# A two-layer graph kernel on one core: the turn is reordered, and x1 is transposed by VectorE and transfers instead of TensorE

## What was changed

The turn on TensorE becomes Y(m), V(m), S(m), T(m+2), Q(m), O(m+2), with both halves of T together and O two graphs ahead rather than one; loads and splits of adjacency and x move a graph earlier as well. PSUM banks are given out anew. For the 14 graphs that are neither first nor last, all four blocks of x1 are made by ScalarE; VectorE transposes each 32 by 32 square (`turn_squares`), and 16 transfers of 32 KB set the squares in their places (`move_squares`), where ScalarE and VectorE split them. The first and the last graph keep TensorE's transposes. Within VectorE's turn the statistics of the attention output, the split of x1 transposed and `add_input` move to the end, around and behind the evacuation of Q, and `normalise_first` moves between the two halves of y_l. GpSimd's splits and its bias add are issued in pieces of 256 columns. x1b gets two buffers.

```diff
-        Y_BANK = [4, 5]
+        Y_BANK = [0, 1]
         V_BANK = [6, 7, 2, 3]
-        S_BANK = [4, 5, 0, 1]
-        O_BANK = [2, 3]
-        Q_BANK = [4, 5, 6, 7]
-        X1T_BANK = [2, 3]
+        O_BANK = [4, 5]
         T_BANK = [0, 1]
-        FOLD_BANK = [4, 5]
-        BIAS_BANK = 6
+        FOLD_BANK = [2, 3]
+        BIAS_BANK = 2
...
+        def s_bank(m, half=0):
...
+            return V_BANK if half == 1 else [0, 1, 4, 5]
...
+        def q_bank(m):
+            return [0, 1, 6, 7] if is_last(m) else V_BANK
...
+        def x1t_bank(m):
+            return V_BANK if is_first(m) else T_BANK
...
+        def dve_part(m, half):
+            return () if is_moved(m) else (2 * half,)
...
+        def is_moved(m):
+            return exists(m) and not is_first(m) and not is_last(m)
+        def turned(m, c):
+            if is_moved(m):
+                return x1t_f[:, c, :].rearrange("p (g k j) -> p k g j", g=GROUPS, k=BLOCKS)
+            return psum[:, x1t_bank(m)[c], :].rearrange("p (k g j) -> p k g j", g=GROUPS, k=BLOCKS)
...
+        def by_node(tile, c):
+            return tile[:, c, :].rearrange("p (k g j) -> p k g j", g=GROUPS, k=BLOCKS)
...
+            def move_squares(m):
+                reach(sp, x1s_out, m - 1, 1, 1)
+                reach(sp, x1tl_out, m - 1, 2, 2)
+                for g in range(GROUPS):
+                    for b in range(GROUPS):
+                        sp.dma_start(x1t_f[b * SQUARE:(b + 1) * SQUARE, :, g * P:(g + 1) * P],
+                                     x1s[g * SQUARE:(g + 1) * SQUARE, b::GROUPS, :, :].rearrange("p c k j -> p c (k j)")
+                                     ).then_inc(x1t_moved, 16)
...
-                    reach(pe, u_out, m - 1, 4, 2)
+                    reach(pe, tl_out, m + 1, 2, 2)
...
-                    make_o(m + 1)
                 if is_last(m + 1):
                     make_x1t(m + 1, 0)
                     make_x1t(m + 1, 1)
+                if is_first(m + 2):
+                    make_first_t()
+                    fold_weights()
+                    pe.wait_ge(w0h_out, 1)
+                    pe.wait_ge(w0l_out, 1)
+                elif exists(m + 2):
+                    make_t(m + 2, 0)
+                    make_t(m + 2, 1)
+                if is_first(m + 1):
+                    pe.wait_ge(id_in, 16)
+                    make_x1t(m + 1, 0)
+                    make_x1t(m + 1, 1)
+                    fold_biases()
                 if is_last(m):
...
+                if exists(m + 2):
+                    make_o(m + 2)
...
             def scale_x1(m, half):
-                k = 2 * half + 1
                 reach(act, shift1_out, m, 2, half + 1)
-                nc.scalar.activation(x1[:, k, :], r[:, k, :], ACT.Identity, bias=shift1[:, k:k + 1],
-                                     scale=mrstd1[:, k:k + 1]).then_inc(x1_out_act, 1)
+                if half == 0 and exists(m - 1):
+                    reach(act, x1b_out, m - 1, 1, 1)
+                    if is_moved(m - 1):
+                        reach(act, x1s_out, m - 2, 1, 1)
+                for k in act_part(m, half):
+                    nc.scalar.activation(x1[:, k, :], r[:, k, :], ACT.Identity, bias=shift1[:, k:k + 1],
+                                         scale=mrstd1[:, k:k + 1]).then_inc(x1_out_act, 1)
+            def split_x1t(m):
+                for c in range(CHUNKS):
+                    if is_moved(m):
+                        act.wait_ge(x1t_moved, 16 * GROUPS * GROUPS * m)
+                    else:
+                        reach(act, x1t_mm, 0 if is_first(m) else 1, 2, c + 1)
+                    nc.scalar.activation(by_node(x1t_h, c), turned(m, c), ACT.Copy).then_inc(x1th_out, 1)
...
+                if after:
+                    scale_x1(m + 1, 0)
+                    scale_x1(m + 1, 1)
+                if now:
                     for pair in range(2):
-                        reach(act, v_mm, m, 2, pair + 1)
+                        reach(act, c_out, m, 2, pair + 1)
...
+                        if exists(m - 1) and k < 2:
+                            normalise(m - 1, k)
                     split_weights(BLOCKS - 1)
-                    if later:
-                        split_adj(m + 2, 3)
-                if exists(m - 1) and not is_last(m - 1):
+                if is_last(m):
                     normalise(m - 1, 0)
                     normalise(m - 1, 1)
-                if after and later:
-                    scale_x1(m + 1, 0)
-                    scale_x1(m + 1, 1)
+                if is_last(m + 1):
+                    split_x1t(m + 1)
                 if later:
                     split_t(m + 2, 0)
...
-                if after:
-                    for c in range(CHUNKS):
-                        reach(act, x1t_mm, m + 1, 2, c + 1)
-                        nc.scalar.activation(x1t_h[:, c, :], psum[:, X1T_BANK[c], :], ACT.Copy).then_inc(x1th_out, 1)
-                if later and not is_first(m + 2):
-                    sum_x(m + 2)
+                    if not is_first(m + 2):
+                        sum_x(m + 2)
+                    split_t(m + 2, 1)
+                if after and not is_last(m + 1):
+                    split_x1t(m + 1)
+                if exists(m + 3):
+                    if m + 3 > 1:
+                        split_x(m + 3)
+                    for k in range(BLOCKS):
+                        split_adj(m + 3, k)
...
-                    nc.vector.tensor_tensor(x1t_l[:, c, :], psum[:, X1T_BANK[c], :], as32(x1t_h[:, c, :]),
+                    nc.vector.tensor_tensor(by_node(x1t_l, c), turned(m, c), as32(by_node(x1t_h, c)),
                                             ALU.subtract).then_inc(x1tl_out, 1)
...
-            def normalise_first(m):
-                reach(dve, xsum_out, m, 1, 1)
-                reach(dve, x1b_out, m - 1, 1, 1)
-                for half in range(2):
-                    blocks = slice(2 * half, 2 * half + 2)
-                    reach(dve, rstd1_out, m, 2, half + 1)
-                    nc.vector.scalar_tensor_tensor(mrstd1[:, blocks], x_sum[:, blocks], 0.0, rstd1[:, blocks],
-                                                   ALU.is_gt, ALU.mult).then_inc(mrstd1_out, 1)
-                    reach(dve, mrstd1_out, m, 2, half + 1)
-                    k = 2 * half
-                    nc.vector.scalar_tensor_tensor(shift1[:, k + 1:k + 2], mv1[:, k + 1, 0:1], -1.0,
-                                                   mrstd1[:, k + 1:k + 2], ALU.mult, ALU.mult).then_inc(shift1_out, 1)
+            def normalise_first(m, half):
+                if half == 0:
+                    reach(dve, xsum_out, m, 1, 1)
+                    reach(dve, x1b_out, m - 1, 1, 1)
+                blocks = slice(2 * half, 2 * half + 2)
+                reach(dve, rstd1_out, m, 2, half + 1)
+                nc.vector.scalar_tensor_tensor(mrstd1[:, blocks], x_sum[:, blocks], 0.0, rstd1[:, blocks],
+                                               ALU.is_gt, ALU.mult).then_inc(mrstd1_out, 1)
+                reach(dve, mrstd1_out, m, 2, half + 1)
+                nc.vector.scalar_tensor_tensor(shift1[:, blocks], mv1[:, blocks, 0], -1.0, mrstd1[:, blocks],
+                                               ALU.mult, ALU.mult).then_inc(shift1_out, 1)
+                for k in dve_part(m, half):
                     nc.vector.tensor_scalar(x1[:, k, :], r[:, k, :], mv1[:, k, 0:1], mrstd1[:, k:k + 1],
                                             ALU.subtract, ALU.mult).then_inc(x1_out, 1)
+            def turn_squares(m):
+                reach_x1(dve, m)
+                nc.vector.transpose(x1s[:, :, :, :].rearrange("p b k j -> p k b j"),
+                                    x1[:, :, :].rearrange("p k (b j) -> p k b j", b=SQUARES)).then_inc(x1s_out, 1)
...
-                if is_last(m + 1):
-                    add_input(m + 1)
+                        if after and fo == 0:
+                            normalise_first(m + 1, 0)
+                            normalise_first(m + 1, 1)
+                elif after:
+                    normalise_first(m + 1, 0)
+                    normalise_first(m + 1, 1)
...
                 if now:
+                    for p, col in ((0, V_BANK[0]), (1, V_BANK[2])):
+                        reach(dve, v_mm, m, 2, p + 1)
+                        nc.vector.tensor_scalar(c_key[:, 2 * p:2 * p + 2], psum[:, col:col + 2, FEATURES],
+                                                bqbk[:, 0:1], None, ALU.add).then_inc(c_out, 1)
+                    if is_moved(m + 1):
+                        turn_squares(m + 1)
...
+                if is_last(m + 1):
+                    split_x1t(m + 1)
+                if later:
                     split_t(m + 2, 0)
-                if after and later:
+                    split_t(m + 2, 1)
...
+                elif now:
+                    reach(dve, norm_out, m - 1, 2, 2)
+                    for q in range(BLOCKS):
+                        invert_sums(m, (q,))
```

(165 more changed lines are left out.)

115 lines of the change are left out of this document (24 added, 91 removed).

## What the kernel has to compute

```python
# x: (16, 512, 256), adj: (16, 512, 512), all float32; 16 independent graphs
def gnn(x, a, w0):                       # layer 0
    out = relu((a @ x) @ w0)
    return out * (sum(x != 0, axis=-1, keepdims=True) > 0)
def attend(x, adj):                      # layer 1
    q, k, v = x @ Wq.T + bq, x @ Wk.T + bk, x @ Wv.T + bv
    w = adj * exp(q @ k.T)
    return (w / sum(w, axis=2, keepdims=True)) @ v
x1  = layernorm(x  + gnn(x, adj, w0))
out = layernorm(x1 + attend(x1, adj))
```

## Where the time went without the edit

| | |
|---|---|
| median of three runs | 435.21 us |
| the profiled execution | 435.54 us, its span 433.5 us |
| TensorE busy | 424.8 us, 98% of the span, 2688 matmuls |
| VectorE busy | 349.3 us, 81% |
| ScalarE busy | 280.0 us, 65% |
| GpSimd busy | 193.4 us, 45% |
| stages of a middle turn on the chain of waits, from 259.85 us | Y 1.36 + 0.45 + 0.45 + 0.45 us, V 2.87, S 5.47, O 2.83, Q 5.74, T 2.74 twice, transposes 0.88 |
| mean of one VectorE instruction | y_l 743 ns, t_l 691 ns, statistics of u 414 ns |
| mean of one ScalarE instruction | exponential 682 ns, wgt_h 628 ns, x1 or output block 601 ns, t_h 597 ns |

### One profiled run, no edit

How to read it: one execution, slowest core, us unless ns; L and a number is a source line. 1 busy time by engine, 2 the same in 40 slices (tenths; PEclk the granted TensorE clock), 3 DMA queues, 4 the chain that set the end, 5 groups by cost and what they waited for, 6 DMA issues and landing times.

```text
span 433.5 us, 7570 instructions
## 1 busy us (share of the span) xinstructions
PE 424.8 (98%) x2688; PEld 384.3 (89%) x2688; DVE 349.3 (81%) x932; ACT 280.0 (65%) x569; POOL 193.4 (45%) x160
## 2 busy tenths in 40 slices
PE   7999999999999999999999999999999999999994
PEld 6889899898998989899898988989899898988994
DVE  4868698796978969698796978969698796968796
ACT  3685675767757586675767757586675767753763
POOL 2363364624536264354625536264354625532031
PEclk9999999999999999999999999999999999999998
DMA  7803105023060420505023060410505023010102
GB/s 260 281 31 100 47 2 191 5 62 133 0 197 2 109 86 18 177 0 189 8 64 132 0 196 0 126 72 23 174 0 183 12 65 131 2 50 0 51 0 98
DMA packets 15733, 35.49 MB, mean 82 GB/s; under 512 B 1744, under 2 KB 3024, under 8 KB 15696
## 3 DMA queue, kind: packets, MB, share of 16 engines
q1 hardware_dynamic: 15120, 34.48, 24.5%
q10 hardware_dynamic: 576, 0.52, 0.4%
HBM read 26.61 MB, written 8.39 MB: 81 GB/s over the span
## 4 chain that ended last, share of the span: by engine, by line
PE 92%; DVE 3%; DMA 1%; issue 1%; ACT 1%; POOL 1%; POOLq 0%; SPq 0%; DVEq 0%; ACTq 0%
PE psum L428 20%; PE psum L355 19%; PE psum L331 19%; PE psum L317 10%; PE psum L412 10%; PE psum L282 7%; PE psum L286 3%; PE psum L459 3%; DMA adj<-in_adj_t 1%; DVE wgt L843 0%; DVE wgt_l L835 0%; DVE adj_l L786 0%; PE psum L263 0%; DVE y_l L803 0%; ACT wgt_h L620 0%
## 5 line engine op out<-in xcount | busy, mean ns | idle before, releaser
L914 POOL TENSOR_TENSOR adj_l<-adj,adj_h 128x512 fp32r<-128x512 f32 x56 | 72.0, 1298 | 117.8 <-ACT adj_h L543 117.8
L428 PE MATMUL psum<-v_l,wgt_h 128*128 128x258 f32 x240 | 67.7, 282 | 0.0
L428 PE MATMUL psum<-v_h,wgt_l 128*128 128x258 f32 x240 | 67.7, 282 | 0.0
L428 PE MATMUL psum<-v_h,wgt_h 128*128 128x258 f32 x240 | 67.6, 282 | 0.0
L953 POOL TENSOR_TENSOR x1b<-x,bv 128x1024 f32<-128x1024 f32 x16 | 38.2, 2386 | 52.4 <-DVE u L692 51.2
L679 DVE TENSOR_TENSOR t_l<-psum,t_h 128x512 fp32r<-128x512 f32 x32 | 22.1, 691 | 43.8 <-ACT t_h L547 43.8
L637 ACT ACTIVATE wgt<-psum,c_key 128x512 f32<-128x512 f32 x60 | 40.9, 682 | 21.6 <-PE psum L331 21.4
L615 ACT ACTIVATE wgt_h<-wgt 128x512 fp32r<-128x512 f32 x60 | 37.7, 628 | 16.1 <-DVE wgt L855 16.1
L355 PE MATMUL psum<-adj_h,x_h 128*128 128x512 f32 x120 | 47.7, 402 | 0.3 <-POOL x_l L940 0.3
L355 PE MATMUL psum<-adj_l,x_h 128*128 128x512 f32 x120 | 46.6, 392 | 0.8 <-DVE adj_l L786 0.8
L331 PE MATMUL psum<-x1t_l,y_h 128*128 128x512 f32 x120 | 46.9, 391 | 0.0
(11 more groups left out here) (118 smaller groups left out, 1190.2 us busy)
## 6 DMA issues: line engine op xcount, KB each, us to landing
adj<-in_adj_t SPq DMA_DIRECT2D x64, 256.0 KB, 5.4
xin<-in_x SPq DMA_DIRECT2D x15, 512.0 KB, 5.9
out<-yout SPq DMA_DIRECT2D x15, 512.0 KB, 3.0
xin<-in_x ACTq DMA_DIRECT2D x4, 128.0 KB, 6.5
wq_f<-in_wq_bq SPq DMA_DIRECT2D x1, 258.0 KB, 6.0
w_f<-in_w SPq DMA_DIRECT2D x1, 256.0 KB, 5.7
wk_f<-in_wk SPq DMA_DIRECT2D x1, 256.0 KB, 5.9
wv_f<-in_wv_t SPq DMA_DIRECT2D x1, 256.0 KB, 6.2
```

What stands on the lines that cost most here:

```text
L428: last = nc.tensor.matmul(psum[:, Q_BANK[q], 0:VCOLS], st[:, k, q * P:(q + 1) * P], mv[:, k, :], start=(k == 0 and n == 0), stop=(k == BLO ...
L914: nc.gpsimd.tensor_tensor(adj_l[:, k, :], adj[:, m % RING, k, :], as32(adj_h[:, k, :]), ALU.subtract).then_inc(adjl_out, 1)
```

## Measured

New time over old: 1.012, so slower.

The changed kernel takes 440.71 us (median of four runs, 438.21 to 441.31) against 435.11 us of the kernel before (median of four): a ratio of 1.012, with a 95% interval from 1.0107 to 1.0133. The profiled execution's span grew from 433.5 to 438.7 us.

The account below looks back on a forecast made before the run. TensorE's matmuls were taken to bound the middle, 26.00 us a turn; without 14 x 0.87 = 12.2 us of transposes 423.0 us, plus about 6 us of scores waiting on VectorE: 429 us, range 422 to 438.

Parts of the forecast that it names:

- What leaves the chain: Middle turns, TensorE: eight transposes of 0.87 us leave fourteen graphs, 12.2 us off the chain, 423.0 us if VectorE and ScalarE keep up.
- the predicted floor of 25.1: Middle of the kernel: a turn of 25.1 us on TensorE without transposes, if VectorE and ScalarE keep up.
- The loop through VectorE: Third query to next scores: VectorE about 10.3 us against TensorE's 9.8; scores wait some 0.4 us in 14 turns, about 6 us.
- GpSimd's pieces: VectorE stops waiting for GpSimd's long pieces, which held two tiny shift instructions to 2.12 us; quarter pieces hold it less.
- The squares: Transfers of transposed x1 have room: they start some 8 us into the turn, wanted behind T near 17 us.
- The other side: Middle turns: ScalarE delivers weights and t_h late, VectorE's loop stretches to 26.3 us, 439 us; slower by over 0.3%: 0.19.
- Start and end: First and last parts of the kernel, which keep TensorE's transposes, stay as they are.

## Afterwards

### Why the prediction was wrong

**The main cause.** The change took the transposes off TensorE, but its new order made a loop with no slack, in which VectorE alone sets the pace from the end of the third attention query to the next scores; and inside that loop it put two VectorE steps (the split of x1 transposed and the variances) on top of GpSimd's split of the next x. GpSimd holds VectorE up there by about 0.9 us a turn. With GpSimd's splits in that stretch left out, the kernel took 426.9 us instead of 440.7, and the mean of one x1 split fell from 964 to 682 ns, that of one variance from 345 to 163 ns. With all work kept, but the statistics of the last two query blocks and the variances moved out of the loop, it took 427.8 us.

**What leaves the chain: right.** The prediction took 14 times 0.87 us, 12.2 us, off TensorE. TensorE's busy time fell by 11.1 us, and in the run with these statistics and variances moved the chain in the middle was TensorE again, in turns of 25.3 us, close to the predicted floor of 25.1.

**The loop through VectorE: found, but mis-sized, and this is the step that failed.** The prediction set VectorE's series from the third query to the scores, 10.26 us by its terms, against TensorE's 9.84 us in the same stretch, and gave back 0.4 us a turn, 6 us in all. In the trace VectorE's part took 10.79 us. The mean turn, from the first to the last scores, took (403.81 - 34.99) / 14 = 26.34 us; the old turn without transposes is 26.00 - 0.87 = 25.13. So 1.21 us a turn were given back, 17 us in 14 turns, which is more than the 12.2 us saved. The terms of the sum, as one middle turn shows them:

- The split of x1 transposed was priced at 1.29 us, from the time when it read PSUM. It took 1.74 us (1.73 to 2.31 in 12 of the 14 turns), because its first input had moved to SBUF and GpSimd was reading SBUF; 1.19 us when GpSimd was quiet.
- The variances were priced at 0.8 us with their aggregation; they took 0.95. The two variances alone took 0.57 us, and 0.20 with GpSimd quiet.
- Evacuating the third and the fourth query, with their statistics, was priced at 1.0 us each; it took 1.17 and 1.13.
- `add_input`, which adds x to a later graph's layer-0 output and takes its statistics, was priced too high, 4.25 us instead of 3.7; this hid part of the error.
- A scores stage that has waited takes 5.70 us instead of 5.47, and 0.14 us pass from VectorE's last low part of Y to the first matmul; neither was in the sum.

With GpSimd quiet the turn was (390.52 - 34.92) / 14 = 25.40 us, 0.94 us less: most of the 1.21 us is GpSimd. The rest, 0.27 us, is the order, for which the prediction had 0.4.

**What brings the two engines together.** In the trace ScalarE splits the next x right behind its split of x1 transposed, for which it waits until the squares have landed (2.94 us in the turn looked at). That split of x ends at 236.85 us and GpSimd starts on its low part at 236.93, while VectorE's split of x1 transposed runs from 236.44 on. So the arrival of the squares releases both sides of the collision at nearly the same time. No run parted them, so what that would give is not shown.

**GpSimd's pieces: half right.** The prediction expected that pieces of a quarter hold VectorE less. They do: with whole instructions the kernel took 458.9 us, some 6 us of that for a clock that fell in four turns. But it looked for the hold only where the old trace showed it, at the two small shift instructions (949 ns on average before, 152 after), and not at the instructions that the change newly exposed. The Trainium skill, page "SBUF — State Buffer", section "Who interferes with whom", says that a VectorE instruction with two SBUF inputs contends with a GpSimd instruction that reads SBUF. The same page, section "SBUF: two separate sides", says that whichever of the two starts first keeps the shared ports for its whole instruction, and the other waits. The traces agree: one instruction of the split of x1 transposed took 686 ns on average from PSUM, 964 ns from SBUF and 682 ns from SBUF with GpSimd quiet, and with whole GpSimd instructions the pair took up to 4.5 us.

**VectorE as such is not full.** Leaving out 0.86 us of statistics a turn behind the third query gave 428.4 us; leaving out the same instructions for the first two queries gave 439.26 us, no measurable gain on 440.7. The place of the work decides, not its amount.

**The squares: the size was wrong, the verdict held.** The transfers that set the transposed squares in their places had about 9 us of room in the prediction, from the transpose to the end of T. The 16 issues alone took 11.2 us in one turn (222.28 to 233.48 us), since each occupied the queue for 0.60 us in the median, and some for longer; ScalarE could split the squares from 234.76 us on, 12.5 us behind the transpose's end, and waited for them 36.2 us in all. Its split was ready about half a microsecond before VectorE took it, so the wait for them did not itself lengthen that turn; they have no room left either, as the kernel without the statistics of the last two query blocks showed, where 11% of the chain in a middle stretch was the issue of these transfers.

**The other side.** The prediction's strongest way to a slower kernel named 26.3 us a turn and 439 us. The mean turn of 26.34 us and 440.7 us came out, and VectorE's loop was the way, with 34% of the chain that ended last. The reason named with it, ScalarE late with weights and t_h (the high part of T's result), was not: ScalarE has 2% of that chain and sat waiting for the squares itself.

**Start and end: right, within 0.7 us.** The first full scores stage starts 3.47 us later, of which 2.83 is O of the second graph that now comes ahead of it; from the last one to the end it is 34.8 us before and 34.9 after. The 14 turns between took 367.17 us before, with one O more in them, so 364.34 us without it, and 368.82 after: 4.5 us. With 0.64 at the start and 0.1 at the end that makes the 5.2 us by which the profiled span grew; the medians differ by 5.6.

### What to carry to other kernels

When an operand moves from PSUM to SBUF, do not carry over the old duration of the instruction that reads it: look at what GpSimd does in that stretch, and price the hold. When a reordering makes engine A wait for a series on engine B once per turn, add up that series against A's own work in the same stretch; a margin of half a microsecond is no margin, and work that need not be in the series (here the statistics of an output that is needed much later) should be moved out before anything is made faster.

### What was not expected of the hardware

- A 32 KB transfer within SBUF kept the issuing queue for 0.60 us in the median of 224 (586 to 1,305 ns) and landed 1.9 us behind its issue; sixteen of them took 11.2 us of issue in one turn.
- A VectorE instruction on 128x2 elements, the variance, was held up as well while GpSimd worked: 345 ns on average, against 163 with GpSimd quiet.
- GpSimd's own time grew as well: 512 columns of the adjacency took 1,298 ns whole before, 1,465 ns whole in the new order, and 1,706 ns as two pieces of 256 in the kernel after.
- With whole GpSimd instructions TensorE's granted clock fell to 0.50, its lower level of 1.2 GHz, in the scores of four turns, as from 202 to 204 us, and was back at 1.00 within 6 us; these scores took 7.15 to 7.33 us rather than 5.7. TensorE had stood idle for 2.4 to 3.0 us before each. But before the scores at 63.32 and at 230.48 us it had stood idle for 3.13 and 3.08 us, and the granted clock stayed at 1.00; what makes the difference, no run here shows. In the middle of the changed kernel, whose longest such wait was 1.7 us, it stayed at 1.00.
